# Attention pipeline of a metaformer layer: another order of the two score products on TensorE and of the exponentials on ScalarE

## The edit

Within a step of the pipeline the instructions stay the same; their order on two engines is another. On TensorE, `scores_first` was true in steps 12 to 96 of even number; now the transposed scores come ahead of the scores in every step. On ScalarE, a step's order was: side copies, scores' exponential, evacuation of the weighted values (one step in 8), transposed exponential, logarithm of the row sums (one step in 8, for the first head ahead of the scores' exponential). Now it is: side copies, logarithm, transposed exponential, evacuation, scores' exponential.

```diff
             for s in range(STEPS):
                 for turn in turns_at(s):
                     side(*turn)
-                if s == TT:
-
-                    log_sums(0)
-                if s < TILES:
-
-                    act.wait_ge(s_max, s + 1)
-                    act.activation(neg_s[:, s % COPIES, :], neg_s[:, s % COPIES, :], ACT.Exp, bias=neg_max[:, s:s + 1],
-                                   scale=-1.0, accum_out=row_sum[:, s:s + 1]).then_inc(s_exp, 1)
+                if s % TT == 0 and 0 < s <= TILES:
+
+                    log_sums(s // TT - 1)
+                if 0 <= s - LAG + 1 < TILES:
+                    exp_products(s - LAG + 1)
                 done = s - LAG - AV_LAG + 1
...
                     act.copy(o_s[:, hd % 2, :], ps[:, AV_BANK, 0:AV_W]).then_inc(av_ev, 1)
-                if 0 <= s - LAG + 1 < TILES:
-                    exp_products(s - LAG + 1)
-                if s % TT == 0 and TT < s <= TILES:
-                    log_sums(s // TT - 1)
+                if s < TILES:
+
+                    act.wait_ge(s_max, s + 1)
+                    act.activation(neg_s[:, s % COPIES, :], neg_s[:, s % COPIES, :], ACT.Exp, bias=neg_max[:, s:s + 1],
+                                   scale=-1.0, accum_out=row_sum[:, s:s + 1]).then_inc(s_exp, 1)
...
                 if 0 <= j < TILES:
                     group_weights(j)
-                if scores_first(s):
+                if False:
                     for tile in s_at(s):
                         scores(tile)
                 if 0 <= j + 1 < TILES:
                     transposed(j + 1)
-                if not scores_first(s):
+                if True:
                     for tile in s_at(s):
                         scores(tile)
```

## What the kernel has to compute

```python
qkv = x.reshape(b, n, c) @ W_qkv                 # x is layer-normalized first; n = 1024, c = 384
attn = softmax(einsum('bhnd,bhmd->bhnm', q, k) * scale, axis=-1)
gw = softmax(einsum('bhnd,hmd->bhnm', q, gp) / t, axis=-1)        # 20 group points a head
group_weight = einsum('bhnm,bhkm->bhnk', gw, gw)
attn = attn * group_weight
attn = attn / (attn.sum(axis=2, keepdims=True) + 1e-08)           # over the query axis
out = einsum('bhnm,bhmd->bhnd', attn, v)
x = x + out @ W_proj
# then x = x + gelu(layernorm(x) @ w_fc.T) @ w_proj.T, both weights Kronecker products
```

## Baseline

| | |
|---|---|
| time, median of 3 runs | 324.55 us (323.76 to 325.12) |
| the profiled execution | 326.49 us, span of its slowest core 324.7 us |
| spans of the 8 cores | 320.6 to 324.7 us, clock 0.995 to 1.0 |
| PE busy | 308.5 us (95%) |
| DVE busy | 271.6 us (84%) |
| ACT busy | 254.9 us (79%) |
| POOL busy | 175.6 us (54%) |

### One profiled run, no edit

How to read it: one execution, slowest core, us unless ns; L and a number is a source line. 1 busy time by engine, 2 the same in 40 slices (tenths; PEclk the granted TensorE clock), 3 DMA queues, 4 the chain that set the end, 5 groups by cost and what they waited for, 6 DMA issues and landing times.

```text
span 324.7 us, 6251 instructions; the slowest of 8 cores (320.6 to 324.7 us)
## 1 busy us (share of the span) xinstructions
PE 308.5 (95%) x2035; PEld 205.6 (63%) x2035; DVE 271.6 (84%) x516; ACT 254.9 (79%) x397; POOL 175.6 (54%) x395
## 2 busy tenths in 40 slices
PE   5999869999999999999999999999999999999895
PEld 5887746666756667676766666756656564554572
DVE  3649975998999999889889899999999996666953
ACT  1246887979889999888987989999999996652692
POOL 4557744556973596348566656754533445551400
PEclk9999997999999999999999999999999999999999
DMA  6785795033037314620600734147022040000014
GB/s 173 182 239 122 187 230 135 0 84 78 7 72 183 73 33 113 163 53 1 145 18 1 182 81 101 42 105 172 9 66 51 4 110 7 16 0 14 1 50 145
DMA packets 14434, 27.99 MB, mean 86 GB/s; under 512 B 4418, under 2 KB 9186, under 8 KB 14402
## 3 DMA queue, kind: packets, MB, share of 16 engines
q1 hardware_dynamic: 13346, 26.16, 33.0%
q10 hardware_dynamic: 1056, 1.43, 1.5%
HBM read 5.44 MB, written 1.57 MB: 22 GB/s over the span
## 4 chain that ended last, share of the span: by engine, by line
PE 39%; POOL 24%; issue 21%; DVE 8%; DMA 3%; ACT 3%; SPq 2%; POOLq 0%; DVEq 0%
POOL crec L640 8%; PE ps L1086 6%; PE ps L1056 6%; PE ps L1037 6%; PE ps L1018 4%; POOL vc L649 4%; DVE neg_s L1332 3%; PE ps L962 3%; PE ps L905 3%; POOL y L690 2%; PE ps L1154 2%; DVE attn L1346 2%; PE ps L1166 2%; DMA y<-x 2%; PE ps L1124 1%
## 5 line engine op out<-in xcount | busy, mean ns | idle before, releaser
L1346 DVE CUSTOM_DVE_ANT_0 attn<-ps,attn 128x1024 f32<-128x1024 f32 x96 | 117.1, 1220 | 26.7 <-PE ps L1056 24.2
L827 ACT ACTIVATE neg_s<-neg_s,neg_max 128x1024 f32<-128x1024 f32 x96 | 110.5, 1152 | 20.3 <-DVE neg_s L1332 17.5
L1332 DVE TENSOR_SCALAR_CACHE_REDUCE neg_s<-ps 128x1024 f32<-128x1024 f32 x96 | 116.2, 1215 | 0.9 <-PE ps L1018 0.8
L816 ACT ACTIVATE attn<-ps 128x1024 f32<-128x1024 f32 x96 | 97.6, 1017 | 10.8 <-PE ps L1037 10.3
L640 POOL TENSOR_TENSOR crec<-csum,minus_one 128x1 f32<-128x1 f32 x95 | 52.1, 548 | 70.9 <-DVE csum L1346 70.8
L1056 PE MATMUL ps<-gb_st,ga_st 96*128 96x512 f32 x192 | 71.6, 454 | 0.5 <-DVE csum L1346 0.3
L1037 PE MATMUL ps<-q_st,k_st 98*128 98x512 f32 x192 | 63.5, 412 | 3.6 <-DMA q_st<-lse_lo 2.0
L1018 PE MATMUL ps<-k_st,q_st 96*128 96x512 f32 x192 | 64.2, 418 | 2.7 <-DVE neg_s L1332 2.3
L1086 PE MATMUL ps<-attn,vc 128*32 128x256 f32 x768 | 51.8, 385 | 0.1
L1037 PEld LDWEIGHTS ps<-q_st,k_st 98*128 98x128 f32 x192 | 33.9, 190 | 20.6 <-ACT attn L816 10.0
L1018 PEld LDWEIGHTS ps<-k_st,q_st 96*128 96x128 f32 x192 | 32.1, 189 | 19.6 <-DVE neg_s L1332 14.4
(11 more groups left out here) (134 smaller groups left out, 335.2 us busy)
## 6 DMA issues: line engine op xcount, KB each, us to landing
ga_st<-g_hi SPq DMA_DIRECT2D x24, 128.0 KB, 2.3
gb_st<-g_hi SPq DMA_DIRECT2D x24, 128.0 KB, 2.3
k_st<-k_hi SPq DMA_DIRECT2D x23, 128.0 KB, 2.3
q_st<-q_hi SPq DMA_DIRECT2D x22, 128.0 KB, 2.3
k_st<-k_lo SPq DMA_DIRECT2D x12, 128.0 KB, 2.4
ga_st<-g_lo SPq DMA_DIRECT2D x12, 128.0 KB, 2.4
gb_st<-g_lo SPq DMA_DIRECT2D x12, 128.0 KB, 2.3
attn_t<-o_s SPq DMA_DIRECT2D x47, 32.0 KB, 1.9
```

Of the source, the lines that this page charges most:

```text
L816: act.activation(attn[:, j % RING, :], wide(st_bank(j)), ACT.Exp).then_inc(st_exp, 1)
L827: act.activation(neg_s[:, s % COPIES, :], neg_s[:, s % COPIES, :], ACT.Exp, bias=neg_max[:, s:s + 1], scale=-1.0, accum_out=row_sum[:, s:s ...
L1332: dve.tensor_scalar(neg_s[:, s % COPIES, :], wide(s_bank(s)), -1.0, 3.4e38, ALU.mult, ALU.min, accum_out=neg_max[:, s:s + 1]).then_inc(s_m ...
L1346: dve.tensor_tensor_reduce(a, wide(gg_bank(j)), a, 1.0, 1e-8, ALU.mult, ALU.add, csum[:, j:j + 1]).then_inc(a_ok, 1)
```

## A guess before measuring

The prediction took VectorE's product, waiting for group weights delayed on TensorE by ScalarE's late transposed exponential, to set the pace; 0.2 to 0.3 us in 42 pairs made 8 to 12 us, taken as 8: 316.5 us, range 309 to 326.

## Timing with the edit

Run time went down by 1.5%.

The changed kernel takes 320.81 us (median), the kernel before 324.23 us beside it; the ratio is 0.985, with a 95% interval of 0.981 to 0.989. It is faster by 1.5%. Timed once more the ratio was 0.987 (0.983 to 0.991). Medians are over all runs of a kernel, while ratios leave out runs in which cores showed a lower granted clock and a longer span, such as the one of 342.33 us (clock 0.869 on two cores) among the four of the changed kernel. The forecast of 316.5 us had the direction; its gain of 8 us is 1.7 times the 4.8 us that the ratio gives and 2.3 times the 3.4 us between the two medians.

What follows compares the result with a forecast made beforehand.

Steps and rivals of the forecast that it cites:

- The path: the product waits for group weights that start late, behind transposed scores that wait for ScalarE: VectorE idles 26.7 us ahead of its 96 products, 24.2 of them for the group weights' matmul, in every second step.
- With the transposed exponential ahead of the scores' exponential it is there when TensorE asks: On ScalarE: it no longer waits for the step's maximum, so transposed scores, with 0.41 us idle before, follow group weights at once.
- 0.2 to 0.3 us back in each of 42 pairs of steps, 8 us in all: Steps 13 to 96: 42 pairs give 8 to 12 us; 8 taken, as pairs with projections or side copies gain less.
- What bounds it next: Pairs with a TensorE projection or ScalarE side copy gain less: ScalarE busy 31.9 of 35 us, TensorE 34.7 in one stretch.
- The scores' exponential, now last, has room: On ScalarE, at the end of a step: it can come last, as three copies of the scores are kept.
- The earlier logarithm only helps: On ScalarE: the row sums' logarithm comes earlier in its step, which only helps; no size given.
- The way to the other side, ScalarE idle for the transposed scores at the head of each step: ScalarE has 0.2 us a step to spare; 0.06 lost beyond that in 96 steps makes about 330 us; slower 0.17.

## Afterwards

### Why the direction was right and the gain smaller than forecast

The main cause, shown by runs. The changed kernel keeps every instruction of the pipeline and reorders two engines. Before, two waits of TensorE delayed the group weights, on which VectorE's product waits: for ScalarE's transposed exponential ahead of the transposed scores, and, in the steps of even number, for the maximum ahead of the scores. The change removes the first (10.0 us of idle weight loading before, no longer among the listed waits) and halves the second (14.4 to 7.5 us). From the first to the 93rd product the kernel gains 5.4 us (233.71 to 228.32), and the whole is 1.5% faster (4.8 us by the ratio, where 8 were forecast). VectorE's waits ahead of the product, for group weights and for the transposed exponential, fell, on cores with a granted clock of 1.0, from 22.9 to 17.6 us, which is this gain. It takes both orders: with ScalarE's new order alone the kernel gained 0.3 us there, with TensorE's alone 1.9, with both 5.0 to 5.4 in two measurements. In steps with little projection work neither order alone gained more than 0.4 us in 20 steps (50.07 and 50.45 us against 50.48), both together 1.5 (48.99). The transposed scores of one step, their exponential and the transposed scores of the next follow one another; one late member on either engine kept TensorE waiting, 0.38 us in a step with ScalarE's order alone and 0.61 us with TensorE's.

Point by point:

- *The path: the product waits for group weights that start late, behind transposed scores that wait for ScalarE.* Right. In steps 69 and 70, the two that the prediction was read from, the second group weights start 1.81 us behind the first product instead of 2.04, and the product's wait falls from 0.42 to 0.21 us.
- *With the transposed exponential ahead of the scores' exponential it is there when TensorE asks.* True of the whole change and not of its ScalarE half, to which the prediction gave it: alone that left 8.3 of 10.0 us of the wait, and a ratio of 0.996. TensorE's order is needed to get the transposed scores out early enough, and in the steps with a q or k projection it alone brings 1.1 of the 1.2 us.
- *0.2 to 0.3 us back in each of 42 pairs of steps, 8 us in all.* This is the step that failed, by size: those 42 pairs gave 4.8 us (218.36 to 213.54), 0.11 us a pair. The light pairs, with little projection work, gave 0.15 us, the q or k pairs 0.15 and the groups from 73, 81 and 89, in which VectorE also splits a head's logarithms, none. The prediction saw that pairs with other work would give less, but allowed little for it: 42 times 0.2 to 0.3 is 8.4 to 12.6 us, and it took 8. It read waits of 0.41 and 0.42 us in one pair and took half of that or more as time that would come back in every pair, without working out what bounds each kind of pair next.
- *What bounds it next.* With q or k projections it is TensorE's own work: 5.29 us a pair, and with two thirds of the projections left out 4.93, nearly the pace of the light pairs. In the light pairs, 4.90 us, it is a loop of hand-overs: maximum, scores, weighted values, group weights, product, next maximum. The trace of the kernel with shorter projections shows it: TensorE waits there for the maximum (0.32 us), and VectorE for the group weights (0.21 us). Two thirds of a v projection taken from TensorE elsewhere in the pair changed nothing (29.39 against 29.41 us in the 12 light steps that hold one); half of the weighted values left out, which stand inside the loop, brought 9.79 us for four steps down to 9.15, VectorE's own pace of 2.29 us a step, and the kernel from 321.27 to 311.91 us. Where VectorE also splits logarithms (29.83 us for 12 steps before, 29.84 after), its two extra instructions of 0.27 and 0.28 us filled the wait of one of the group's two pairs already before the change; the other pair kept a wait of 0.28 us before and after, which went only with half of the weighted values left out (9.96 us for four steps, then 9.66).
- *The scores' exponential, now last, has room.* Right: VectorE is not held by it anywhere in the list of waits.
- *The earlier logarithm only helps.* It does no harm and helps little: alone it cut GpSimd's wait from 21.4 to 2.8 us at a ratio of 1.0009 (0.9975 to 1.0044), and brought 0.3 us in steps 93 to 100 (17.18 to 16.85), where the whole change brings 1.1.
- *The way to the other side, ScalarE idle for the transposed scores at the head of each step.* The idle time came, 27.3 us of it where it had been 10.3, and took the place of waiting for maxima, which fell from 17.5 to 2.0 us; both together rose by 1.5 us only. With ScalarE's new order alone it had a small price, 0.2 us in each of two groups of four steps (10.54 against 10.35); with both orders those groups were back at 10.34.

What a full TensorE does not tell. In the changed kernel 77% of the chain of waits lies on TensorE, without a gap over whole pairs; here it is in two steps with a v projection (start us, us, what; line 968 is the projection):

```profile
196.98 0.46 PE ps L1035 x2
197.44 0.47 PE ps L1016 x2
197.91 1.00 PE ps L1084 x16
198.91 0.66 PE ps L1054 x2
199.57 0.47 PE ps L1035 x2
200.04 0.47 PE ps L1016 x2
200.51 0.89 PE ps L968 x8
```

The 0.89 us of the projection look like time that the kernel would give back, and two thirds of such projections left out gave none: the loop through VectorE is as long. The Trainium skill says in "Perfetto Trace Analysis", section "Identifying the Most-Contended Engine", that for TensorE the busy share of matmuls is no good measure of how close a kernel is to roofline. The runs agree: in the changed kernel the trace has TensorE busy for all 9.79 us of steps 69 to 72 and for all 10.56 us of steps 45 to 48, and only in the second did taking projections off shorten the time (9.81 and 9.78 us with two thirds of them left out).

Steps 57 to 60 take 11.51 us in every kernel because VectorE is the bound there: besides its four products and four copies it splits a head's logarithms and twice takes the logits of the group weights, and is busy 11.41 of the 11.51 us before and after.

What stays open: why the change leaves the wait of 0.28 us in the second pair of the groups with a split, and why the first four steps differ between the two measurements of the changed kernel (9.50 and 9.94 us); neither was tried.

### What to carry to other kernels

When engines hand a tile round and each keeps its own order, an order on one engine is judged together with the orders of its partners: here two halves worth 0.3 and 1.9 us were worth 5.0 to 5.4 together. A wait that a change removes gives back only the distance to the next bound, so work out that bound for each kind of step, by each engine's own work and by each loop of hand-overs, before the idle times are added up. To learn whether an engine that looks full is the bound, take work from it at two places, inside and outside the loop: only the place that shortens the loop answers.

### What the runs showed of the hardware

The steady part repeats very exactly: on cores with a granted clock near 1.0 the distance between products four steps apart agrees within 0.03 us from run to run (9.79 to 9.82 us in the light groups, 10.56 to 10.60 in those with q or k projections, in two measurements of the changed kernel), and the split groups, which only the kernel with half of the weighted values changes, take 9.93 to 9.96 us on both chips that the experiments ran on. The starts and ends around it scatter more: the first product starts at 47.76 to 49.41 us on the cores compared, and from the first to the 93rd product the eight cores of one run differ by 0.4 us in the kernel before (233.65 to 234.05) and by 0.7 in the one with ScalarE's order alone (233.14 to 233.84), so the 0.3 us that this order gains there is within that scatter. In the steady part differences of half a microsecond could therefore be put down to a kind of step even where two ratios of whole kernels could not be told apart (0.9964 and 0.9969).
